# The opening of a two-layer gated cross-attention kernel in a new order

**Trace summary.** How to read it: one execution, slowest core, us unless ns; L and a number is a source line. 1 busy time by engine, 2 the same in 40 slices (tenths; PEclk the granted TensorE clock), 3 DMA queues, 4 the chain that set the end, 5 groups by cost and what they waited for, 6 DMA issues and landing times.

```text
span 789.4 us, 14684 instructions
## 1 busy us (share of the span) xinstructions
PE 617.6 (78%) x4699; PEld 504.9 (64%) x4699; DVE 543.4 (69%) x1412; ACT 412.0 (52%) x724; POOL 151.4 (19%) x154
## 2 busy tenths in 40 slices
PE   1647988888856996848989897500799999999993
PEld 0545777776625784627877776200588888888883
DVE  5466477777167867455777772562699999999981
ACT  1311677778725332305555555211667777777850
POOL 8222103110000000252142210127001111101111
PEclk9966799999755998768999997555699999999998
DMA  5432345332040020373464220114973561534112
GB/s 135 109 101 57 79 114 121 78 77 60 1 122 0 20 58 1 82 199 84 99 135 102 66 60 2 45 64 136 355 229 67 160 181 31 182 94 118 22 15 56
DMA packets 56639, 73.40 MB, mean 93 GB/s; under 512 B 8474, under 2 KB 51334, under 8 KB 56550
## 3 DMA queue, kind: packets, MB, share of 16 engines
q1 hardware_dynamic: 51638, 67.98, 30.8%
q0 software_dynamic: 4928, 4.49, 3.7%
HBM read 79.38 MB, written 8.72 MB: 112 GB/s over the span
## 4 chain that ended last, share of the span: by engine, by line
PE 57%; DVE 13%; issue 9%; ACT 7%; SPq 5%; DMA 4%; POOL 3%; DVEq 0%; ACTq 0%; POOLq 0%
PE bank L620 38%; SPq L391 5%; PE bank L733 4%; PE bank L746 3%; ACT pT L979 2%; DVE junk L1207 2%; PE bank L858 2%; PE bank L710 2%; PE bank L867 2%; POOL x_slots L592 2%; DMA qm<-nm 1%; PE bank L662 1%; PE bank L755 1%; DMA xres<-in_x_dram 1%; ACT bank L961 1%
## 5 line engine op out<-in xcount | busy, mean ns | idle before, releaser
L1368 DVE TENSOR_TENSOR e_lo<-e_raw,e_hi 128x1024 fp32r<-128x1024 f32 x120 | 142.8, 1216 | 15.5 <-ACT e_hi L1029 15.3
L1029 ACT ACTIVATE e_hi<-e_raw 128x1024 fp32r<-128x1024 f32 x120 | 123.0, 1057 | 20.5 <-DMA e_raw<-in_L_ffn_W_dram 17.9
L710 PE MATMUL bank<-ks,qm 98*100 98x362 f32 x256 | 91.2, 399 | 8.4 <-DMA ks<-k_hi 2.5
L733 PE MATMUL bank<-qm,ks 98*128 98x200 f32 (+1 forms) x384 | 82.2, 302 | 13.9 <-DMA qm<-nm 9.4
L984 ACT ACTIVATE pT<-bank,maskT 128x400 f32<-128x400 f32 (+1 forms) x96 | 56.1, 593 | 44.7 <-PE bank L733 43.9
L733 PEld LDWEIGHTS bank<-qm,ks 98*128 98x128 f32 (+1 forms) x384 | 65.3, 201 | 22.0 <-issue 14.8
L1207 DVE CUSTOM_DVE_ANT_0 junk<-bank,mrow 100x361 f32<-100x361 f32 x128 | 61.0, 529 | 21.3 <-PE bank L710 18.9
L620 PE MATMUL bank<-e_hi,h_hi 128*128 128x256 f32 (+1 forms) x224 | 66.6, 297 | 8.1 <-DVE h_lo L1351 6.1
L620 PE MATMUL bank<-e_hi,xst_hi 128*128 128x512 f32 x160 | 68.0, 425 | 2.9 <-DVE e_lo L1368 2.2
L600 POOL DMA_INDIRECT sums<-yo,goal x20 | 31.1, 1556 | 199.9 <-DVE yo L1441 168.1
L1207 DVE CUSTOM_DVE_ANT_0 junk<-bank,fnat 100x361 f32<-100x361 f32 x128 | 60.6, 529 | 11.1 <-PE bank L710 11.1
(11 more groups left out here) (259 smaller groups left out, 1393.2 us busy)
## 6 DMA issues: line engine op xcount, KB each, us to landing
e_raw<-in_L_ffn_W_dram SPq DMA_DIRECT2D x120, 512.0 KB
ks<-k_hi SPq DMA_DIRECT2D x128, 90.5 KB, 2.2
ks<-k_lo SPq DMA_DIRECT2D x64, 90.5 KB, 2.2
cnat<-in_ctx_dram SPq DMA_DIRECT2D x16, 256.0 KB, 2.8
qs<-q_hi SPq DMA_DIRECT2D x32, 100.0 KB, 2.2
x_slots<-w_raw SPq DMA_DIRECT2D x1, 2580.0 KB, 11.8
xs<-x_slots SPq DMA_DIRECT2D x20, 129.0 KB, 3.3
cnat<-in_ctx_dram SPq DMA_DIRECT2D x16, 105.0 KB, 2.7
```

The source lines that it names most:

```text
L710: pe.matmul(bank[2 + x_ % 3][0:S, 0:NK + 1], qm[n % 3][:, h, :], ks[n % 3][:, h // 2, :], start=True, stop=True).then_inc(sn_ready, 1)
L733: ins = pe.matmul(bank[U % 2][0:KT[t], c:c + 2 * S], ks[n % 3][:, g2, 128 * t:128 * t + KT[t]], qm[n % 3][:, 2 * g2:2 * g2 + 2, :], start= ...
L1029: act.activation(e1[j % 2][0][:, c], e1_raw[:, c], ACT.Copy).then_inc(r_high, 1)
L1368: dve.tensor_tensor(e1[j % 2][1][:, c], e1_raw[:, c], e1[j % 2][0][:, c].bitcast(F32), ALU.subtract)\
```

**Starting point.**

- median of 3 runs: 792.76 us (792.63 to 794.6)
- the profiled execution's own time: 791.15 us
- its span in the profile: 789.4 us
- TensorE, matmul: 617.6 us busy, 78%
- VectorE: 543.4 us, 69%
- ScalarE: 412.0 us, 52%
- GpSimd: 151.4 us, 19%
- mean granted TensorE clock: 0.867

**Reference program.**

```python
# B=8 batches, 100 query rows, 361 context rows, width 256, 16 heads of 16
x = x + tanh(g_xattn[0]) * L0_xattn(layernorm(x), ctx, bias=fside)   # softmax(q k^T / 4 + bias) v, wo
x = x + tanh(g_ffn[0])   * L0_ffn(layernorm(x))                      # 8 experts, top 2, cosine router, gelu
x = x + tanh(g_xattn[1]) * L1_xattn(layernorm(x), ctx, ctx, mask)    # with biases
x = x + tanh(g_ffn[1])   * L1_ffn(layernorm(x))                      # 8 experts, top 2, silu, three matrices
```

**Patch.** The list begins with `head_order`: the norm and `LX` of batches 0 to 3, their queries, the context of batch 0, the transposed context of batch 1, the second half of the norm's statistics, and two preparations. `KP` and `VP` of batch 1 stand between the maxima of batch 0; `LX` of batches 4 to 7 and their queries stand in the units of batch 0, and the other preparations in those of batches 1 and 2. x is loaded in two halves. The weights of layer 0 are loaded from ScalarE's queue, which also issues the low strips of the first queries and of batch 0's keys; SyncE issues their high strips as soon as the high parts are written. Each product waits for the split of its own weight instead of all four. GpSimd makes the constants that are used later after the first maxima have been placed, and the small loads wait on three semaphores instead of one.

```diff
 
+def head_order():
+
+    transposes, keys, values = context(0)
+    return ([("LS", 0, 0), ("AW", 0, 0)] + [("LX", 0, b) for b in range(4)] + [("AW", 0, 1), ("Q", 0, 0, 0), ("Q", 0, 0, 1)]
+            + transposes + [("QL",)] + keys + [("AW", 0, 2), ("KL",)] + values + context(1)[0]
+            + [("LS", 0, 1), ("PR", 0), ("PF", 0), ("AW", 0, 3)])
+
+
 def attention_order(layer):
 
     n0 = layer * B
-    order = [("SN", n0, h) for h in range(H)] + [("MT", n0)] + [("SN", n0 + 1, h) for h in range(4)]
+    order = []
+    for h in range(H):
+        order.append(("SN", n0, h))
+        if layer == 0:
+            order += {3: [("KP", 1, 0)], 6: [("KP", 1, 1)], 9: context(1)[2]}.get(h, [])
+    order += [("MT", n0)] + [("SN", n0 + 1, h) for h in range(4)]
     for b in range(B):
         n = n0 + b
         heads = [("SN", n + 1, h) for h in range(4 if b == 0 else 0, H)] if b + 1 < B else []
@@ -73,6 +86,13 @@
                 order += {1: transposes, 3: keys, 10: values}.get(u, [])
             if u == 8 and b + 1 < B:
                 order.append(("MT", n + 1))
+            if layer == 0 and b == 0:
+                order += {2: [("XN", 0)], 4: [("LX", 0, 4)], 5: [("LX", 0, 5)], 6: [("LX", 0, 6)], 7: [("LX", 0, 7)],
+                          9: [("Q", 0, 1, 0)], 11: [("Q", 0, 1, 1)]}.get(u, [])
+            if layer == 0 and b == 1 and u == 4:
+                order.append(("PR", 1))
+            if layer == 0 and b == 2:
+                order += {4: [("PB", 0)], 7: [("PM", 0)], 11: [("PC", 0)]}.get(u, [])
         order += [("PV", n, v) for v in range(UNITS - 3, UNITS)] + [("OE", n)]
     order += [("O1", n0 + B - 1), ("O2", n0 + B - 1), ("O3", n0 + B - 1)]
     return order
...
-    prep = [("PB", 0), ("PM", 0), ("PC", 0), ("PF", 0)]
-    order = (norm_order(0) + [("AW", 0, c) for c in range(4)] + query_order(0) + sum(context(0), [])
-             + [("PR", 0)] + prep + sum(context(1), []) + attention_order(0)
+    order = (head_order() + attention_order(0)
              + norm_order(1) + ffn0_order()
              + norm_order(2) + query_order(1) + sum(context(B + 1), []) + attention_order(1)
              + norm_order(3) + ffn1_order())
...
+    def store_strip(engine, dst, strip, part, cols, loaded):
+
+        for i in range(4):
+            engine.dma_start(
+                dst[32 * strip:32 * strip + 32].rearrange("p (rt i) n -> p rt i n", i=4)[:, :, i, :].bitcast(F32),
+                part[32 * i:32 * i + 32, :, cols].bitcast(F32)).then_inc(loaded, 16)
 
...
-
-        sp.dma_start(xres[:], x.rearrange("b s d -> s b d")).then_inc(loaded_x, 16)
-        load_weights(0, w0)
+        sp.dma_start(xres[:, 0:4], x[0:4].rearrange("b s d -> s b d")).then_inc(loaded_x[0], 16)
         load_context(0)
+        sp.dma_start(fnat[:], fside[0, 0]).then_inc(loaded_f, 16)
+        sp.dma_start(xres[:, 4:B], x[4:B].rearrange("b s d -> s b d")).then_inc(loaded_x[1], 16)
+        for dst, src in ((cw[:, 0, :], f0["centroids"]), (cw[:, 1, :], f0["w_route"]),
+                         (tg[:, 0:2], g_xattn.rearrange("(a e) -> a e", a=1).to_broadcast((128, 2))),
+                         (tg[:, 2:4], g_ffn.rearrange("(a e) -> a e", a=1).to_broadcast((128, 2)))):
+            sp.dma_start(dst, src).then_inc(loaded_gates, 16)
...
         def key_strips(n):
+            if n == 0:
+                sp.wait_ge(high_done, high_order[("KP", 0, 1)] + 1)
+                store_strip(sp, ks[0], 0, kT[0], slice(0, NK + 1), ks_loaded[0])
+                store_strip(sp, ks[0], 2, kT[0], slice(0, NK + 1), ks_loaded[0])
+                return
             sp.wait_ge(split_done, job[("KP", n, 1)] + 1)
             if n >= 3:
                 sp.wait_ge(st_ready, UNITS * (n - 2))
-            store_strips(ks[n % 3], (kT[0], kT[1], kT[0]), slice(0, NK + 1), ks_loaded[n % 3])
+            for strip, part in enumerate((kT[0], kT[1], kT[0])):
+                store_strip(sp, ks[n % 3], strip, part, slice(0, NK + 1), ks_loaded[n % 3])
 
         def query_strips(l, half):
+            cols = slice(half * HALF, half * HALF + HALF)
+            if l == 0 and half == 0:
+                sp.wait_ge(high_done, high_order[("Q", 0, 0, 1)] + 1)
+                store_strip(sp, qs, 0, qT[0], cols, qs_loaded)
+                store_strip(sp, qs, 1, qT[0], cols, qs_loaded)
+                return
             sp.wait_ge(split_done, job[("Q", l, half, 1)] + 1)
-            if l or half:
-                sp.wait_ge(qm_ready, B * l + 4 * half)
-            store_strips(qs, (qT[0], qT[0], qT[1]), slice(half * HALF, half * HALF + HALF), qs_loaded)
...
-        sp.wait_ge(w_split, 4)
-        load_weights(1, w1)
...
+
         for s in order:
             if s[0] == "Q" and s[2:] == (0, 1):
                 query_strips(s[1], 0)
+            elif s == ("MT", 0):
+                sp.wait_ge(w_split, 4)
+                for i, name in enumerate(("wq", "wk", "wv", "wo")):
+                    sp.dma_start(w_raw[:, i], w1[name].rearrange("(k p) n -> p k n", p=128)).then_inc(loaded_w[1], 16)
             elif s[0] == "CT" and s[2] == 1 and s[1] + 1 < 2 * B:
                 load_context(s[1] + 1)
             elif s[0] == "KP" and s[2] == 1:
...
                 if l == 1:
                     mask_row(n)
             max_rows(n0)
+            if l == 0:
+                later_constants()
             for n in range(n0 + 2, n0 + B):
...
+            pe.wait_ge(w_split, 8 if n >= B else 4)
             split_matmul(dst[0:S, 0:D], [(both(aT, A, k, A), both(w_at, A, 3, k, A)) for k in range(2)])\
                 .then_inc(product, 1)
...
+        def load_weights(first):
+            for i, name in list(enumerate(("wq", "wk", "wv", "wo")))[first:first + 2]:
+                act.dma_start(w_raw[:, i], w0[name].rearrange("(k p) n -> p k n", p=128)).then_inc(loaded_w[0][i], 16)
+
+        load_weights(0)
+
...
         def norm_root(s):
-            i = s[1]
-            square_root((rs[:, 0], rs[:, 1]))
+            rows = slice(4 * s[2], 4 * s[2] + 4) if len(s) == 3 else slice(0, B)
+            square_root((rs[:, 0, rows], rs[:, 1, rows]))
+            if s == ("LS", 0, 0):
+                load_weights(2)
...
+        def query_low_strip(s):
+            act.wait_ge(split_done, job[("Q", 0, 0, 1)] + 1)
+            store_strip(act, qs, 2, qT[1], slice(0, HALF), qs_loaded)
+
+        def key_low_strip(s):
+            act.wait_ge(split_done, job[("KP", 0, 1)] + 1)
+            store_strip(act, ks[0], 1, kT[1], slice(0, NK + 1), ks_loaded[0])
...
         def prepare(s):
-            act.wait_ge(loaded_small, 16 * N_SMALL)
+            if s[1]:
+                return
+            act.wait_ge(loaded_gates, 64)
             square_root((crs[:, 0:1], crs[:, 1:2]))
```

More of the change, by code:

```diff
@@ L286, in gated_layers @@
     m1.close()
-    loaded_x, loaded_small, out_done = sem("loaded_x"), sem("loaded_small"), sem("out_done")
-    loaded_w = [sem("loaded_w0"), sem("loaded_w1")]
+    loaded_x, loaded_small, out_done = [sem("loaded_x0"), sem("loaded_x1")], sem("loaded_small"), sem("out_done")
+    loaded_f, loaded_gates, late_const = sem("loaded_f"), sem("loaded_gates"), sem("late_const")
+    loaded_w = [[sem(f"loaded_w0{i}") for i in range(4)], sem("loaded_w1")]
     loaded_ctx = [sem("loaded_ctx0"), sem("loaded_ctx1")]
@@ L325, in gated_layers @@
     b_parts = nc.dram_tensor("b_parts", (E, 2, 2, FF + D), F32).ap()
-    N_SMALL = 14
+    N_SMALL = 9
     w3v = f1["W3"].rearrange("e (j p) d -> e p j d", p=128)
@@ L363, in load_mask @@
             sp.dma_start(mrow_i[:, n % 2], mask[n % B, 0].to_broadcast((S, NK))).then_inc(loaded_mask[n % 2], 16)
-        def load_weights(l, w):
-            for i, name in enumerate(("wq", "wk", "wv", "wo")):
-                sp.dma_start(w_raw[:, i], w[name].rearrange("(k p) n -> p k n", p=128)).then_inc(loaded_w[l], 16)
-        sp.dma_start(xres[:], x.rearrange("b s d -> s b d")).then_inc(loaded_x, 16)
-        load_weights(0, w0)
-        load_context(0)
+        sp.dma_start(xres[:, 0:4], x[0:4].rearrange("b s d -> s b d")).then_inc(loaded_x[0], 16)
+        load_context(0)
+        sp.dma_start(fnat[:], fside[0, 0]).then_inc(loaded_f, 16)
[4 more added lines that the diff above has]
+            sp.dma_start(dst, src).then_inc(loaded_gates, 16)
         small = [(nat2[0:8, :], f0["b1"]),
@@ L375, in _ @@
                  (rows8[:], f0["b2"]),
-                 (cw[:, 0, :], f0["centroids"]), (cw[:, 1, :], f0["w_route"]),
                  (rt_raw[:, :, 16:24], f1["Wr"].rearrange("(k p) e -> p k e", p=128)),
                  (brb[:], f1["br"].rearrange("(a e) -> a e", a=1).to_broadcast((S, E))),
-                 (tg[:, 0:2], g_xattn.rearrange("(a e) -> a e", a=1).to_broadcast((128, 2))),
-                 (tg[:, 2:4], g_ffn.rearrange("(a e) -> a e", a=1).to_broadcast((128, 2))),
-                 (fnat[:], fside[0, 0]), (mnat_i[:], mask.rearrange("b u v k -> (b u v) k")),
+                 (mnat_i[:], mask.rearrange("b u v k -> (b u v) k")),
```

(133 more changed lines are left out.)

**Forecast.** The prediction took the opening, one dependent chain of waits and small steps rather than a full engine, as the bound. A first unit 15 us early and 5 us of costs gave -10 us, so 782.8 us, with 775 to 790 holding 8 in 10.

**Effect.** The edit saved 1.2% of the run time.

The kernel after the change takes 782.87 us (median of four executions) against 792.69 us for the kernel before: ratio 0.9878, 95% interval 0.9836 to 0.9919. The ratios leave out executions in a slower state, one here (795.14 us, the others 782.26 to 783.36) and three in the experiments (1369.87, 786.73 and 784.63 us); the medians count them. The profiled execution took 782.26 us, its span is 780.4 us against 789.4.

What follows compares the result with a forecast made beforehand.

Steps and rivals of the forecast that it cites:

- x lands near 5, four normalisations end near 15, queries near 20, keys near 27: In the opening: expected times in us for the load of x, four normalisations, the queries and the keys.
- The first maximum near 39, 24 us early: End of the opening: with batch 0's strips there by 34 and VectorE busy until about 39, 63.32 moves up some 24 us.
- The strips of batch 1 are issued from 46, and the first unit starts near 60, 15 us early: Between the maxima: twelve strips take three times 2.52 us to issue, land near 56; batch 1's four maxima precede the unit.
- Batch 0's units pay 4 us for the moved rows: Inside batch 0's units: moved transposes and queries cost about 4 us, since TensorE is busy 17.92 of 20 us there.
- The late preparations cost about 1 us: Inside the units: late preparations add about 1 us; VectorE has room at 14.78 of 20 us.
- the way to a slower kernel: First units: late strips and inserted work stall TensorE into the low clock, losing 15 us plus 3, 796 us; slower 0.04.

**Why the prediction was right in its sum and wrong in its parts.**

The forecast was 782.8 us with a range of 775 to 790; 782.87 was measured. The direction and its reason hold: the opening was a chain of small dependent steps, and steps taken out of it let the attention begin earlier.

**The main cause is the move of the second half of the rows.** Moving only the normalised rows and queries of batches 4 to 7 into the units of batch 0 made the kernel 0.9889 of its time before (interval 0.9851 to 0.9927); the whole change on the same chip made 0.9869 (0.9816 to 0.9923). With the whole change but these rows back in the opening the time was 1.0018 of before (0.9985 to 1.0051). Moved alone, the rows take 5.75 us off the start of the first unit, and batch 0's units take 20.80 us with the rows inside against 20.93 without: they were hidden there. Within the whole change they were almost hidden: 20.69 us with them, 19.43 without.

**The other parts together came to nothing that the runs can show.** They brought the first unit of the attention (its first score product, 75.06 us before) forward by another 4.4 us (from 69.31 to 64.94) and gave it back in batches 1 to 3, which took 59.85 us instead of 54.97. With the late preparations and constants put back in front of the attention those batches took 54.95 us again, and batch 3 left at 142.78 us, 2.3 us ahead of the kernel with only the rows moved (145.08). With all loads and strips issued from one queue again the first unit moved by 0.1 us.

Step by step, as the forecast had it:

- *x lands near 5, four normalisations end near 15, queries near 20, keys near 27.* Measured: 6.20, 19.41, 24.93 and 31.57 us. The step that failed is the normalisations, 4.4 us late, of which 1.2 are the load of x; the queries and keys after them were late by the same. In the timeline of the kernel after, GpSimd's fills and VectorE's operations on SBUF end together:

```profile
7.34 2.51 POOL L542 MEMSET ks<- 2x2896 f32 x1
...
15.06 2.51 POOL L546 MEMSET ks<- 2x2896 f32 x1
```

```profile
8.05 1.82 DVE L1198 TENSOR_SCALAR rs<-mv 100x4 f32<-100x4 f32 x1
...
15.08 2.64 DVE L1205 TENSOR_SCALAR xn<-xres,mv,rs 100x256 f32<-100x256 f32 x1
...
39.65 0.17 DVE L1198 TENSOR_SCALAR rs<-mv 100x4 f32<-100x4 f32 x1
```

  The addition to the variance starts at 8.05 us and ends at 9.87, 0.02 us after the fill that was running; the second half's addition, at 39.65 us with GpSimd idle, takes 0.17. The normalisation of one batch starts at 15.08 and ends at 17.72, 0.15 us after the fill ends at 17.57; beside GpSimd operations of 0.2 to 0.3 us the kernel before did one in 0.40 us. In the kernel before too the addition (0.80 us) and two normalisations (1.27 and 1.51 us) ended right after a fill, but its last fill of 2.51 us was over at 12.78, ahead of the normalisations; the change put one of 2.51 us beside the fourth. The Trainium skill, page "SBUF — State Buffer", section "Who interferes with whom", says that a `tensor_scalar`, copy or cast of VectorE that uses both port pairs and an operation of GpSimd exclude each other for the whole instruction, whichever starts first. The rows agree: 1.82 us against 0.17.

- *The first maximum near 39, 24 us early.* It came at 46.93, 16.3 us early. The keys were 4.6 us late and the strips 5 (the first score, which waited for them, ran at 38.95 us instead of 34 or so), and the list on VectorE behind them (values, context, second statistics, centroid root, bias copies, last weight split) was longer than thought. With the statistics, the root and the split taken out of that place the first maximum moved to 39.49 us, so it is the list and not the strips.

- *The strips of batch 1 are issued from 46, and the first unit starts near 60, 15 us early.* They were issued from 53.01 and the unit started at 64.94, 10.1 us early. That part of the lead is given back between the maxima was right: the 16.3 us of the first maximum shrank to 10.1, by 6 where the forecast had 9. But the strips were not the last wait: the scores of batch 1 behind them had run, and TensorE stood idle for 0.77 us more until batch 0's maxima were in place. That transfer, in the chain of the kernel before and of the one after:

```profile
73.26 1.66 DMA qm<-nm
```

```profile
61.54 3.27 DMA qm<-nm
```

  The forecast has no term for it. The change issues the four weight loads of layer 1 at that moment (from 60.69 us). In all six traces with the loads there the transfer takes 3.1 to 3.3 us, in the two without 1.66; the loads were not moved alone, so that they are the cause is likely and not shown.

- *Batch 0's units pay 4 us for the moved rows.* They paid 0 to 1.3 us: 20.69 us against 20.93 before, and against 19.43 with the rest of the change and the rows in the opening. This term was mis-sized because it took the units for full, from a row of 100 to 120 us, which lies in batches 1 and 2 at a granted clock of 1.00. In batch 0 of the kernel before TensorE is busy 19.24 of 20.93 us, but at 0.70. With the rows inside it is busy 19.88 of 20.69 us at 0.85. The difference stands at the end of the batch, first before, then after (the third figure from the end is the granted clock):

```profile
87.00:90.00 3.00, 2.10 (x26) 1.60 (x28) 0.26 (x1) 2.89 (x7) 0.47 (x1) 0.61 0.62 148
90.00:93.00 3.00, 3.00 (x24) 2.71 (x17) 0.42 (x1) 0.52 (x2) 0.54 (x2) 0.50 0.56 128
```

```profile
77.00:80.00 3.00, 2.31 (x16) 1.81 (x13) 1.07 (x4) 2.92 (x9) 0.00 (x0) 1.00 0.45 104
80.00:83.00 3.00, 3.00 (x44) 2.73 (x43) 1.12 (x3) 1.83 (x4) 1.03 (x2) 1.00 0.57 142
```

  Before, the clock falls to 0.50 after a stretch with TensorE busy 2.10 of 3 us. With the rows inside it stays at 1.00 to the end of the batch, in all six traces that have them there; the other trace without them, the change with the rows put back, falls to 0.53. So the rows stand in place of time at the low clock; why the clock held with them was not tested.

- *The late preparations cost about 1 us.* They and the late constants cost 5.0 us in batches 1 to 3, five times the term, and what the forecast named as the way to a slower kernel, stalls that let the clock fall, happened on a small scale. The clearest place is at the start of batch 3. GpSimd's mask product, VectorE's cast of the router weights and TensorE's wait behind it, in the kernel after:

```profile
123.64 2.85 POOL L581 TENSOR_TENSOR qm<-qs,hmask 98x1600 fp32r<-98x1600 f32 x1 [2.20 <-PE bank L776]
```

```profile
124.09 2.45 DVE L1332 CAST rt_hi<-rt_raw 128x48 fp32r<-128x48 f32 x1
```

```profile
127.28 0.41 PE L753 MATMUL bank<-ks,qm 98*100 98x362 f32 x1 [1.57 <-DVE mx L1280]
```

  The cast of 48 columns takes 2.45 us and ends at 126.54, right after the product at 126.49; so it is in all five traces that have it there. Where the preparations stood in front, the same cast took 0.19 us:

```profile
44.12 0.19 DVE L1328 CAST rt_hi<-rt_raw 128x48 fp32r<-128x48 f32 x1
```

  In the kernel after it stands on VectorE's list ahead of the next maxima, on which TensorE waits 1.57 us. The windows of 3 us after it, same kernel:

```profile
125.00:128.00 3.00, 1.43 (x12) 1.17 (x11) 2.96 (x7) 2.04 (x5) 1.49 (x1) 1.00 0.01 3
128.00:131.00 3.00, 2.70 (x17) 2.35 (x15) 2.97 (x13) 2.16 (x5) 0.00 (x0) 0.72 0.45 121
131.00:134.00 3.00, 3.00 (x16) 3.00 (x14) 1.50 (x6) 1.14 (x4) 0.00 (x0) 0.71 0.01 2
```

  TensorE is busy 1.43 of 3 us, and then the granted clock is 0.72 and 0.71 for two windows, a mix of its levels of 1.2 and 2.4 GHz. Batch 3 takes 20.82 us instead of 18.30. All five traces with these preparations inside the units have batch 3 at 20.4 to 20.8 us; the three without have it at 18.3 to 18.4. Which of the moved preparations does how much in batches 1 and 2 was not separated.

Sum of the measured parts: 10.1 us early, 0.2 more in batch 0, 5.0 us back in batches 1 to 3, so 5.4 us of lead when batch 3 leaves (150.89 against 145.48). The profiled spans differ by 9.0, 3.6 more. Far from the change, in the last batch of layer 1, the kernel after takes 4.7 us less, and other stretches give 1.1 of that back. First the kernel before, then the one after:

```profile
478.46:492.70 14.24, 12.07 (x132) 9.81 (x132) 2.57 (x7) 7.42 (x15) 0.00 (x0) 0.64 0.00 1
```

```profile
473.60:483.11 9.51, 8.13 (x132) 6.26 (x132) 2.56 (x7) 7.37 (x14) 0.00 (x0) 1.00 0.01 3
```

The same 132 matmuls ran at a granted clock of 0.64 and of 1.00. All seven traces other than that of the kernel before have 9.50 or 9.51 us there. One of them is the change with the rows of batches 4 to 7 put back in the opening, and its median, 789.44, was no better than the 787.15 of the kernel before. So these 4.7 us are not a sure gain of the change; with a single trace of the kernel before, whether they belong to it stays open.

What the traces tie to the change is about 5 us. The intervals of its two ratios begin at 6.4 and 6.1 us, so some of the measured gain comes from elsewhere in the kernel, and no run separates it. The chips differ in this: on one, the change with a single queue, with the preparations back in front, with the rows back and with a shorter VectorE list gained 4.7, 8.4, -1.4 and 8.3 us by the ratio, near their leads when batch 3 leaves (7.0, 8.1, -2.0 and 7.9); on the other two the change gained 9.7 and 10.3 us with leads of 5.4 and 4.8, and the rows alone 8.8 with 5.8.

The sum of the forecast met the median by luck, because its errors offset each other: the start of the first unit was set 5 us too early, the cost in batch 0 was 4 us too large, the cost of the late preparations 4 us too small. That leaves 5 us too much gain, and about as much came from outside the opening: in the profiled pair from the granted clock of the last batch of layer 1, in the medians from a place that stays open.

**What to carry to other kernels.**

Take out of an opening what the first results don't need, and look for a stretch with a low granted clock to put it in: the rows cost 0 to 1.3 us in batch 0, where TensorE ran at 0.70 of its clock without them and at 0.85 with them. The same idea costs time in a stretch that runs at full clock: preparations worth 2.2 us in front cost 4.9 us inside three batches of 18.3 us. And when constants are reordered on GpSimd, look at what VectorE does at that moment, since a fill of 2.5 us can hold a VectorE operation of 0.2 to 0.4 us.

**What was not expected of the hardware.**

- A cast of 128x48 took 2.45 us beside a GpSimd product and 0.19 us without one; an addition on 100x4 took 1.82 us beside a GpSimd fill of 2 partitions (2x2896) and 0.17 us without.
- One pause of TensorE (1.43 us busy in 3) was followed by about 6 us at a granted clock near 0.7, and the batch grew by 2.5 us; with 2.09 us busy in 3 (137 to 140 us) the clock stayed at 1.00.
- Executions of one kernel on one chip lay far apart: 783.69 to 793.12 us for the kernel before in 19 executions, 778.13 to 787.91 us in 10 for the change with all loads and strips on one queue. A step of 2 to 3 us in the order of the work is seen in a trace's times and not in medians of a few runs.
